# Feed-forward units shared out anew between VectorE and GpSimd, and weights turned by DMA transposes

## What was changed

Of the 16 down units of a tile, every fourth (d % 4 == 0) now goes through the ring of three pairs, and VectorE scales it and adds it to the output accumulator in one instruction; the other 12 go by ScalarE and GpSimd as before. Both "hidden" products and both "hidden_lo" subtractions of a tile go from VectorE to GpSimd. The weights are turned by `dma_start_transpose` on the SyncE queue, from fp16 in SBUF straight to their place, so that TensorE's 24 transposes and ScalarE's 3 copies of a tile fall away. The down units of a tile begin at step 16 in place of step 20, and those left behind the last tile are dealt out by another list.

```diff
-        FIRST_DOWN = 20
+        FIRST_DOWN = 16
+        def by_dve(d):
+            return d % 4 == 0
...
+        SLOTS = []
+        for unit in range(32):
+            SLOTS.append(("gu", unit))
+            if unit % 8 == 0:
+                SLOTS.append(("down", unit))
...
         def by_pool(item):
-            return item[1] % 3 == (1 if item[0] == OUT else 0)
+            return item[1] % 3 == 1 if item[0] == OUT else item[1] in (1, 3, 6, 9, 11, 14)
...
-        TURN_UP, TURN_DOWN, TURN_GATE = 5, 11, 25
         CONV_DOWN, CONV_GATE, CONV_UP = 7, 21, 27
+        HI_AT0, HI_AT1 = 3, 13
+        POOL_AT = {0: ("h", 0), 4: ("l", 0), 10: ("h", 1), 18: ("l", 1)}
...
# TensorE
-            def turn_q(mat, t, downs_made):
-                pe.wait_ge(q_conv[mat], t + 1)
-                wait_pos(pe, down_copied, 2 * downs_made - 1)
-                bank = psum[:, 6, :].bitcast(F16)
-                for k in range(KT):
-                    last = turn(bank[:, k * P:(k + 1) * P], q_16[:, mat, k * P:(k + 1) * P], ident16[:])
-                last.then_inc(q_turned[mat], 1)
+            def down_fast(t, back, idx, d):
+                slot = DOWN_SLOT[idx]
+                down_operands(t - back, d)
+                pair_free(t, slot)
+                down_half(2 * (slot % 3), t - back, d, 0)
+                down_half(2 * (slot % 3) + 1, t - back, d, 1).then_inc(gu_done, 1)
...
             def down_operands(t, d):
                 if d == 0:
-                    pe.wait_ge(q_ready[DOWN], t + 1)
+                    pe.wait_ge(q_ready[DOWN], 16 * t + 16)
                 if d % 8 == 0:
                     pe.wait_ge(h_lo, t * 2 + (d // 8 + 1))
...
# ScalarE
-            def keep(mat, t):
-                act.wait_ge(q_turned[mat], t + 1)
...
-                run(turned_weights(mat, t), psum[:, 6, :].bitcast(F16), ACT.Copy)\
-                    .then_inc(q_ready[mat], 1)
...
-                    if idx in (9, 13) and has_prev(t):
-                        hidden_hi(t - 1, (idx - 9) // 4)
+                    if idx in (HI_AT0, HI_AT1) and has_prev(t):
+                        hidden_hi(t - 1, int(idx == HI_AT1))
...
# VectorE
+            def add_fast(t, back, idx, d):
+                slot, half, ho = DOWN_SLOT[idx], d // 8, d % 8
+                dve.wait_ge(gu_done, units_made(t, slot))
+                if not isinstance(t, int) or t - back > 0:
+                    dve.wait_ge(gu_added, adds_made(t - 1, slot))
+                v.scalar_tensor_tensor(
+                    out=acc[:, half, ho, :], in0=gu_pair(slot % 3),
+                    scalar=down_scale[:, :, :].rearrange("p h t -> p (h t)")[:, bass.ds(t + (ho * NI - back), 1)],
+                    in1=acc[:, half, ho, :], op0=ALU.mult, op1=ALU.add).then_inc(gu_added, 1)
...
             def tile(t):
-                if has_prev(t):
-                    hidden(t - 1, 0)
-                    hidden(t - 1, 1)
                 for idx in range(32):
                     if idx // 2 % 8:
                         add_group(t, idx)
-                    if idx in (16, 17) and has_prev(t):
-                        hidden_lo(t - 1, idx - 16)
+                    for back, d in downs(t, idx):
+                        if by_dve(d):
+                            add_fast(t, back, idx, d)
...
# GpSimd
+            def tile(t):
+                for idx in range(32):
+                    for back, d in downs(t, idx):
+                        if not by_dve(d):
+                            add_down(12 * (t - back) + slow_rank(d), d // 8, d % 8)
+                    if idx in POOL_AT and has_prev(t):
+                        kind, half = POOL_AT[idx]
+                        if kind == "h":
+                            hidden(t - 1, half)
+                        else:
+                            hidden_lo(t - 1, half)
...
# SyncE
+            def turn_q(mat, t):
+                sp.wait_ge(q_conv[mat], t + 1)
...
+                sp.dma_start_transpose(turned_weights(mat, t).rearrange("p (k o) -> p k o", o=P),
+                                       q_16[:, mat, :]).then_inc(q_ready[mat], 16)
...
+            def tile(t):
+                load_q(GATE, t + 1)
+                load_q(UP, t + 1)
+                if has_prev(t):
+                    turn_q(DOWN, t - 1)
+                    load_q(DOWN, t)
+                turn_q(GATE, t + 1)
+                turn_q(UP, t + 1)
```

More of the change, by code:

```diff
@@ L194, in build @@
         q_conv = [sem(f"q_conv{k}") for k in range(3)]
-        q_turned = [sem(f"q_turned{k}") for k in range(3)]
         q_ready = [sem(f"q_ready{k}") for k in range(3)]
@@ L382, in downs, with slow_rank, in_use, is_first @@
                 yield 2, EARLY + idx // 2
[L384 to L394, removed]
+        def by_dve(d):
+            return d % 4 == 0
+        def slow_rank(d):
+            return d - d // 4 - 1
+        SLOTS = []
[3 more added lines that the diff above has]
+                SLOTS.append(("down", unit))
+        GU_SLOT = {unit: n for n, (kind, unit) in enumerate(SLOTS) if kind == "gu"}
+        DOWN_SLOT = {unit: n for n, (kind, unit) in enumerate(SLOTS) if kind == "down"}
+        def in_use(t, slot):
+            kind, unit = SLOTS[slot]
+            return kind == "gu" or not isinstance(t, int) or t >= 2 or (t == 1 and unit >= FIRST_DOWN)
+        def is_first(slot):
+            kind, unit = SLOTS[slot]
+            return kind == "gu" and unit // 2 % 8 == 0
+        def units_made(t, slot):
+            before = (0, 32)[t] if isinstance(t, int) and t < 2 else 36 * t - 6
+            return before + sum(in_use(t, n) for n in range(slot + 1))
+        def adds_made(t, slot):
+            before = (0, 28)[t] if isinstance(t, int) and t < 2 else 32 * t - 6
+            return before + sum(in_use(t, n) and not is_first(n) for n in range(slot + 1))
         def has_prev(t):
@@ L413, in by_pool @@
         def by_pool(item):
-            return item[1] % 3 == (1 if item[0] == OUT else 0)
-        TAIL_FROM = 16 * (NI - 2) + EARLY
+            return item[1] % 3 == 1 if item[0] == OUT else item[1] in (1, 3, 6, 9, 11, 14)
+        TAIL_FROM = 12 * (NI - 2) + 6
         TAIL_POOL = [item for item in TAIL if by_pool(item)]
@@ L422, in made_by @@
             return 1 + max(n for n, (t, d) in enumerate(items) if t == NI - 1 and d // 8 == half)
-        TURN_UP, TURN_DOWN, TURN_GATE = 5, 11, 25
-        AFTER_TURN = {(TURN_UP + 1) // 2 + EARLY, (TURN_DOWN + 1) // 2 + EARLY, (TURN_GATE + 1 - FIRST_DOWN) // 2}
-        def halves_of(d):
-            return (1, 0) if d in AFTER_TURN else (0, 1)
         CONV_DOWN, CONV_GATE, CONV_UP = 7, 21, 27
-        LAST_USE = (30, 31, 29)
+        HI_AT0, HI_AT1 = 3, 13
+        POOL_AT = {0: ("h", 0), 4: ("l", 0), 10: ("h", 1), 18: ("l", 1)}
         def gu_pair(n):
@@ L638, in _ @@
                              lambda: turn_x(1)), tile_2)
-            def turn_q(mat, t, downs_made):
-                pe.wait_ge(q_conv[mat], t + 1)
-                wait_pos(pe, down_copied, 2 * downs_made - 1)
-                bank = psum[:, 6, :].bitcast(F16)
-                for k in range(KT):
-                    last = turn(bank[:, k * P:(k + 1) * P], q_16[:, mat, k * P:(k + 1) * P], ident16[:])
-                last.then_inc(q_turned[mat], 1)
-            for n in range(LAST_UNITS, 4 * KT):
[L652 to L657, removed]
-                output_unit(n, range(KT))
+            for n in range(LAST_UNITS, 4 * KT):
+                output_unit(n, range(KT))
@@ new lines, in pair_free @@
+            def pair_free(t, slot):
+                tile_of, before = (t, slot - 3) if slot >= 3 else (t - 1, slot + 33)
+                if slot < 3 and not has_prev(t):
+                    return
+                if not in_use(tile_of, before):
+                    before -= 3
+                if is_first(before):
+                    unit = SLOTS[before][1]
+                    pe.wait_ge(gu_first, tile_of * 4 + (2 * (unit // 16) + unit % 2 + 1))
+                else:
+                    pe.wait_ge(gu_added, adds_made(tile_of, before))
@@ L661, in gate_up @@
             def gate_up(t, idx):
                 mat, g, half = idx // 16, idx // 2 % 8, idx % 2
+                slot = GU_SLOT[idx]
                 if idx in (0, 16):
[L665 to L672, removed]
+                    pe.wait_ge(q_ready[mat], 16 * t + 16)
@@ L673, in gate_up @@
+                pair_free(t, slot)
                 for c in range(2):
                     for part in (HI, LO):
-                        last = mm(psum[:, 2 * (idx % 3) + c, :], gu_t[:, mat, g, :],
+                        last = mm(psum[:, 2 * (slot % 3) + c, :], gu_t[:, mat, g, :],
                                   xt[:, (2 * half + c) * CT:(2 * half + c + 1) * CT, part, g, :],
@@ L694, in down_half, with down @@
                 return last
-            def down(t, d, n, order, order_before, turned=None):
+            def down(t, d, n):
                 down_operands(t, d)
```

(113 more changed lines are left out.)

## The program it belongs to

```python
xn = _layernorm(x, axis=-1)
x = x + attn(xn, Wq, bq, ...) + ffn(xn, ...)

def dequant(q, s, g=128):           # q: [out, in] int, s: [out, in // 128]
    return (q.reshape(O, In // g, g) * s[:, :, None]).reshape(O, In)
Wg, Wu, Wd = dequant(gate_q, gate_s), dequant(up_q, up_s), dequant(down_q, down_s)   # inner size 3584
gate_score = silu(einsum('bsh,ih->bsi', xn, Wg))
out = einsum('bsi,hi->bsh', gate_score * einsum('bsh,ih->bsi', xn, Wu), Wd)
```

## Where the time went without the edit

| | |
|---|---|
| median of 3 runs | 2282.23 us (2282.1 to 2282.58) |
| profiled execution, its own time | 2281.19 us |
| its span in the profile | 2279.4 us |
| busy: TensorE, VectorE, ScalarE, GpSimd | 94%, 78%, 69%, 62% |
| granted TensorE clock over the span | 0.997 |
| window of one steady tile, 1500.70 to 1546.40 us: TensorE, VectorE, ScalarE, GpSimd busy | 43.81, 43.40, 33.80, 39.58 us |
| the 512 KB load of down weights, issue to landing (median) | 3.8 us |

### Profiler output for the unedited kernel

How to read it: one execution, slowest core, us unless ns; L and a number is a source line. 1 busy time by engine, 2 the same in 40 slices (tenths; PEclk the granted TensorE clock), 3 DMA queues, 4 the chain that set the end, 5 groups by cost and what they waited for, 6 DMA issues and landing times.

```text
span 2279.4 us, 42051 instructions
## 1 busy us (share of the span) xinstructions
PE 2147.5 (94%) x12704; PEld 1071.7 (47%) x12704; DVE 1782.7 (78%) x1907; ACT 1583.2 (69%) x2647; POOL 1423.2 (62%) x782
## 2 busy tenths in 40 slices
PE   8999999999999899989999999999999999999997
PEld 5555555555555544434444444444444444444444
DVE  5666666666766540099999999999999999999997
ACT  4677888787878651247777777777777777777764
POOL 1444454445444210008888888888888888888887
PEclk9999999999999999999999999999999999999999
DMA  8010000100011116100010001000100010001007
GB/s 277 29 41 33 28 37 28 46 28 37 28 46 74 49 55 237 47 28 29 28 55 28 28 28 55 28 28 28 55 28 28 28 55 28 28 28 55 28 9 295
DMA packets 67483, 122.05 MB, mean 54 GB/s; under 512 B 12784, under 2 KB 41456, under 8 KB 67440
## 3 DMA queue, kind: packets, MB, share of 16 engines
q1 hardware_dynamic: 67440, 121.47, 15.4%
HBM read 96.29 MB, written 25.17 MB: 53 GB/s over the span
## 4 chain that ended last, share of the span: by engine, by line
PE 64%; ACT 14%; DVE 9%; issue 7%; POOL 5%; ACTq 0%; DVEq 0%; DMA 0%; POOLq 0%; SPq 0%
PE banks L675 26%; PE banks L692 12%; PE banks L513 10%; PE banks L612 7%; DVE lower L1156 5%; ACT ctx L849 5%; POOL acc L1264 5%; ACT s_c L820 3%; PE banks L530 3%; ACT lower L977 2%; PE banks L647 2%; ACT stacks L804 1%; DVE sums L1069 1%; DVE turned L1062 1%; ACT L785 1%
## 5 line engine op out<-in xcount | busy, mean ns | idle before, releaser
L1264 POOL TENSOR_TENSOR acc<-acc,lower 128x1024 f32<-128x1024 f32 x432 | 1069.2, 2488 | 331.8 <-ACT lower L977 331.6
L675 PE MATMUL banks<-xt,lower 128*128 128x512 f16 x3584 | 871.1, 379 | 49.6 <-DVE lower L1156 46.7
L977 ACT ACTIVATE lower<-banks,down_scale 128x512 f32<-128x512 f32 x864 | 548.8, 687 | 244.3 <-PE banks L692 240.6
L1156 DVE SCALAR_TENSOR_TENSOR lower<-banks,gate_scale,lower 128x1024 f32<-128x1024 f32 x392 | 486.1, 1277 | 155.9 <-PE banks L675 138.5
L675 PEld LDWEIGHTS banks<-xt,lower 128*128 128x128 f16 x3584 | 337.5, 98 | 482.9 <-DVE lower L1156 101.6
L513 PE MATMUL banks<-wt,xt_tile 128*128 128x512 f16 x2304 | 551.9, 379 | 8.3 <-issue 4.2
L1156 DVE SCALAR_TENSOR_TENSOR lower<-banks,up_scale,lower 128x1024 f32<-128x1024 f32 x392 | 476.7, 1273 | 17.2 <-PE banks L675 10.0
L692 PE MATMUL banks<-lower 128*128 (+1 forms) x1792 | 467.4, 379 | 6.6 <-ACT lower L977 2.0
L1221 POOL TENSOR_TENSOR stacks<-unit,stacks 128x512 f16<-128x512 f32 x192 | 225.3, 1198 | 383.6 <-ACT stacks L804 383.6
L513 PEld LDWEIGHTS banks<-wt,xt_tile 128*128 (+1 forms) x2304 | 212.0, 98 | 205.1 <-issue 7.3
L692 PEld LDWEIGHTS banks<-lower 128*128 (+1 forms) x1792 | 169.3, 98 | 233.8 <-issue 37.4
(11 more groups left out here) (65 smaller groups left out, 1654.9 us busy)
## 6 DMA issues: line engine op xcount, KB each, us to landing
lower<-in_L_ffn_gate_q_dram SPq DMA_DIRECT2D x28, 512.0 KB, 5.7
lower<-in_L_ffn_up_q_dram SPq DMA_DIRECT2D x28, 512.0 KB, 6.4
lower<-in_L_ffn_down_q_dram SPq DMA_DIRECT2D x28, 512.0 KB, 3.8
x_tile<-in_L_attn_x_dram SPq DMA_DIRECT2D x16, 512.0 KB, 3.6
xt_scratch<-xt_tile SPq DMA_DIRECT2D x16, 512.0 KB, 2.7
ctx_scratch<-ctx_parts SPq DMA_DIRECT2D x16, 512.0 KB, 2.9
lower<-ctx_scratch SPq DMA_DIRECT2D x4, 2048.0 KB, 9.1
xt<-xt_scratch SPq DMA_DIRECT2D x4, 2048.0 KB, 16.3
```

The lines of the kernel that those rows point to most:

```text
L675: last = mm(psum[:, 2 * (idx % 3) + c, :], gu_t[:, mat, g, :], xt[:, (2 * half + c) * CT:(2 * half + c + 1) * CT, part, g, :], start=(part ...
L977: run(down_tmp[:, buffer, c * BANK:(c + 1) * BANK], psum[:, 6 + c, :], ACT.Copy, scale=scale)\
L1156: v.scalar_tensor_tensor(out=acc_of[:, half, :], in0=gu_pair(idx % 3), scalar=scale[:, :, :].rearrange("p t k -> p (t k)")[:, bass.ds(t * ...
L1264: g.tensor_tensor(acc[:, half, ho, :], acc[:, half, ho, :], down_tmp[:, buffer, :], ALU.add).then_inc(down_added, 1)
```

## A guess before measuring

TensorE's 41.5 us of matmuls were to bound a tile; with about 1.3 us of stalls, 42.8 us, 3 us less. Over 27 tiles that is 82 us, with a few more at the end: 2197 us, range 2165 to 2270.

## Measured

The edit saved 3.3% of the run time.

The changed kernel takes 2208.33 us (median of four runs, 2207.11 to 2210.67) against 2282.24 us of the kernel before (four runs, 2282.1 to 2282.58). The ratio is 0.9673 with a 95% interval of 0.9662 to 0.9685, so it is 73.9 us or 3.3% faster. The profiled run took 2210.67 us, with a span of 2208.9 us and a granted clock of 0.993.

The account below looks back on a forecast made before the run.

Parts of the forecast that it names:

- TensorE's matmuls need 41.5 us of a tile: Feed-forward tile before the change: 192 matmuls, at 1.73 us for eight, need 41.5 of the tile's 45.75 us.
- the rest is transposes and waits for VectorE: TensorE in a feed-forward tile before: the other 4.2 us are 24 transposes, with waits for bank 6, and stalls behind VectorE.
- VectorE is as full as TensorE, with 45.2 us of work: Tile before: 28 adds of 1.28 us, two hidden_lo of 2.9 and two hidden of 1.8 fill 45.2 of 45.75 us.
- TensorE is the bound and all three engines run within 2 us of it: Feed-forward tile after the change: TensorE 41.5 us as the bound, VectorE 40.9 us, GpSimd 39.9 us.
- uneven work costs 1.3 us a tile: Changed feed-forward tile: bunched VectorE and GpSimd work and a ring of three pairs add about 1.3 us, giving 42.8 us.
- VectorE's three adds at steps 8 and 24: Changed tile: three VectorE adds in a pair of steps take 3.8 us against TensorE's 2.6, part of the 1.3 us.
- GpSimd's five jobs in the first eight steps: Start of a changed tile: five GpSimd jobs take 12.5 us against 10.4, part of the 1.3 us.
- the DMA transposes cost nothing if they land like the loads: Weight turning in a tile: nothing waits if transposes land like the 3.8 us loads; down weights have some 10 us.
- The slower case: DMA transposes of 16 us each: TensorE stands 6 us at down, 3 at gate weights; 50.5 us a tile, about 2410 us.
- 27 tiles gain 3 us each and the end a few more, 85 us in all: Whole kernel: 3 us less on each of 27 tiles, 82 us, plus a few at the end, giving 2197 us.

## Afterwards

### Why the prediction was right

The main cause of the 73.9 us is that two delays of TensorE, one after the other in each feed-forward tile, went at once. One was the turning of the weights, 2.2 us a tile: replacing it alone by DMA transposes made the tile 43.61 us in place of 45.75 and the kernel 52.6 us faster. The other was VectorE, which kept TensorE's banks while it made the hidden products and subtractions. Of its 2.2 us a tile, 1.9 stood right behind the two subtractions. Giving this work to GpSimd, and four down units to VectorE for it, made the tile 43.99 us and the kernel 42.1 us faster alone (the down units then begin at step 16 in place of 20, which no run varied by itself). Together the tile takes 42.79 us, since new waits of 1.3 us come up. Over 25 tiles that is 74.4 us.

- That TensorE's matmuls need 41.5 us of a tile, and that the rest is transposes and waits for VectorE: right. The delays add up to 2.2 and 2.2 us.
- That VectorE is as full as TensorE, with 45.2 us of work: the size was wrong. It came from multiplying the mean length of a record, and records of neighbouring adds overlap. Back to back an add costs 1.22 us, not 1.28, and the work is 43.6 us. With the DMA transposes alone VectorE was busy 99 us of 100 and the tile took just these 43.6 us, though TensorE's matmuls and its delays behind VectorE add up to as much.
- That after the change TensorE is the bound and all three engines run within 2 us of it: right for TensorE (42.03 us busy in a tile of 42.79). VectorE and GpSimd had more room than was said, 39.06 and 37.02 us busy in place of 40.9 and 39.9, as GpSimd's adds fell from 2.49 to 2.37 us and its subtractions take 2.14.
- That uneven work costs 1.3 us a tile: right in size (1.3 us), wrong in most of its place, so that the size was in part luck. VectorE's three adds at steps 8 and 24 cost 0.24 us each. GpSimd's five jobs in the first eight steps made no engine wait. The other 0.80 us came by way of ScalarE, which the prediction left out: at step 13 it waited 2.38 us for GpSimd's second product, and its first group of up then kept TensorE. Moving that one ScalarE instruction four steps later took 0.79 us off the tile and 20.6 us off the kernel.
- That the DMA transposes cost nothing if they land like the loads: right, 3.1 us against the 10 us there are. The slower case had them at 16 us. Only at the end is one on the path: TensorE waits 4.39 us for the last down weights, where in the kernel before it waited 1.08 us ahead of its own transposes and 1.12 us for the copy behind them.
- That 27 tiles gain 3 us each and the end a few more, 85 us in all: the term that was mis-sized is this count, with the few us for the end. 25 tiles gained 2.98 us each, 74.4 us, where 27 times 3 would be 81 (the prediction has 82), and the first tiles and the end together gave nothing. So the time was 2208 us and not 2197.

Neither half of the new shares stands alone, with the DMA transposes and the steps kept. With the hidden work on VectorE again, beside its four down units, the kernel took 2324.21 us; with the four down units on GpSimd again, beside the hidden work, 2335.54 us. Both are slower than the 2282.24 us before, each from one run.

GpSimd's faster adds have their reason in what VectorE no longer does. Where VectorE makes the products and subtractions, the mean of GpSimd's adds was 2.49 us (the kernel before), 2.51 us (DMA transposes alone) and 2.52 us (this work back on VectorE in the changed kernel); in the four kernels where GpSimd makes them it was 2.36 to 2.37 us. In the kernel before, single adds took up to 3.35 us, and VectorE's products and subtractions 1.2 to 3.4 us for the same shape. With this work back on VectorE, a product that began while GpSimd was at an add took 3.10 us, and the products and subtractions that began when GpSimd was between adds took 1.22 us:

```profile
1528.85 2.35 POOL L1259 TENSOR_TENSOR acc<-acc,lower 128x1024 f32<-128x1024 f32 x1 [3.38 <-ACT lower L962]
1529.18 3.10 DVE L1143 TENSOR_TENSOR lower<-lower 128x1024 f32<-128x1024 f32 x1
```

The Trainium skill, SBUF — State Buffer, "Who interferes with whom", says that a VectorE instruction with two inputs in SBUF contends with a GpSimd instruction that reads SBUF, and that one with at most one SBUF input does not, outside the 2-port performance modes. The traces agree: the adds from PSUM kept to 1.27 to 1.29 us throughout.

### What to carry to other kernels

Before adding up an engine's load from mean durations, take the length of a row of back-to-back instructions: here 1.22 us against a mean of 1.28 decided whether VectorE had 2 us of room or none. When two delays lie one after the other on the path, test each removal alone and both together. If both together give less than the sum, look for the wait that the slower version had hidden: here a single ScalarE instruction, placed ahead of others that could have gone first, held 20 of the 95 us. And work that goes to a busy engine has to be paid for with work taken off it, or the whole move is a loss.

### What the runs showed of the hardware

A DMA transpose of a 128 x 1024 fp16 tile from SBUF to SBUF landed in 3.1 us (median of 84, from 3.0 to 3.5), with 1.24 us of the SyncE queue for issuing it. The 84 of them brought the packets of the program from 67,483 to 156,187, 1,056 for each, all the additional ones being small, and the mean DMA share of 16 engines from 15.4% to 21.4%. No engine's instructions became longer by it: in the changed kernel and in the same kernel with the transposes back on TensorE, the mean lengths were 379 and 379 ns for matmuls, 1277 and 1280 for VectorE's adds of gate, 683 and 684 for ScalarE's copies of down units, 2365 and 2363 for GpSimd's adds. The Trainium skill, DMA: Bandwidth & Descriptors, "Latency and other measured facts", states 261 GB/s for the DMA transposes of one kernel, with a non-contiguous middle dimension. By that an estimate for these 256 KB is 1.0 us, so that some 2 us of the 3.1 would be fixed cost; no run here varied the size.

The granted clock fell behind TensorE's longest waits. In the middle of the feed-forward part, in windows of 100 us, it was 1.00 in the kernels whose waits of TensorE were 1.4 us at most. It was 0.97 to 0.98 in the kernel with the hidden work back on VectorE (2324 us) and in the one with all down units back on GpSimd (2336 us), where TensorE waited 2.43 and 2.49 us in one go. In the first of these the eight matmuls that came shortly after such a wait took 3.17 us and not 1.89:

```profile
1533.53 1.04 PE L681 MATMUL banks<-xt,lower 128*128 128x512 f16 x4 [2.43 <-DVE lower L1135]
1534.40 1.48 PE L706 MATMUL banks<-lower 128*128 x4
1535.67 3.17 PE L681 MATMUL banks<-xt,lower 128*128 128x512 f16 x8
```

Over these 3.17 us the granted clock was 0.59, near the lower of its two levels, 1.2 in place of 2.4 GHz. In the 11 us behind them it was 1.00 again.
